# Wv loaded through a second queue, row tiles 0 to 3 in a row, paired turns and nine warm-up products, in an eight-core transformer layer on Trainium2

## The chip, the cores and the metric

The program runs on the eight cores of one Trainium2 chip, each with the same code and its own sixteen graphs. The metric is device microseconds of the slowest core. A core has the engines PE (matrix products, with weight loads), DVE (vector work), ACT (activations and copies), POOL (further elementwise work) and SP, which here only issues transfers. SP and ACT each have a queue of their own for transfers; all bytes are moved by the core's 16 DMA engines.

## The reference

The layer works on `x` of 128 graphs with 64 nodes and 512 features, masked by an adjacency matrix, with 8 heads and a hidden width of 2048:

```python
nx = _layernorm(x, ln1_g, ln1_b)
q = (nx @ Wq + bq).reshape(B, S, HEADS, HEAD_DIM)
k = (nx @ Wk + bk).reshape(B, S, HEADS, HEAD_DIM)
v = (nx @ Wv + bv).reshape(B, S, HEADS, HEAD_DIM)
scores = jnp.einsum('bqhd,bkhd->bhqk', q, k) / np.sqrt(HEAD_DIM)
scores = jnp.where(adj_mask[:, None, :, :], scores, NEG)
attn = jax.nn.softmax(scores, axis=-1)
out = jnp.einsum('bhqk,bkhd->bqhd', attn, v).reshape(B, S, H)
out = out @ Wo + bo
x = x + out
nx = _layernorm(x, ln2_g, ln2_b)
mlp = jax.nn.gelu(nx @ W1 + b1, approximate=False) @ W2 + b2
return x + mlp
```

## The kernel before

A core has 1024 rows: eight row tiles of 128 rows, in two big tiles of 512 rows (`TILES`, `SL` = 4 row tiles each). Every fp32 product is made of three products of halves: an operand is cut into a high part (a copy to a shorter format, on ACT: `cut_hi` for weights, `hi_zT` for rows) and a low part (the rest, on POOL or DVE: `cut_lo`, `lo_zT`); PE multiplies high by low, high by high and low by high.

There is no scheduler: each engine has its instructions written out in order, and semaphores join them. For row tile m the path is: SP loads the rows; DVE makes the statistics (`row_stats`, `mean_and_variance`); POOL makes `rstd` (`norm_power`); DVE makes `z` (`normalise`); PE transposes it in four blocks (`turn`); ACT, for m = 0 DVE, applies the layer norm's scale and shift (`full_zT`, `full_zT0`); ACT makes the high part, DVE the low part. `turn` writes to two banks of PSUM by turns, and waits for the `full_zT` of the tile that used the bank before.

A *unit* is one output tile of 128 x 512: of V for a row tile, or of Q or K for a block of columns. It takes four chunks of the contraction, twelve matrix products. The units of the first big tile run in the order V 0 to 3 (`first_v`, with the next row tile's turn inside), Q, K; beside the K units PE turns row tiles 4 to 7 for the second big tile. Two banks take the units by turns, so a unit waits for ACT to have emptied the bank (`out_unit`) two units before. Then come `unit(1, 0)`, the first scores, and `unit(1, 1)`, which needs the low parts of all of row tiles 4 to 7.

At the start PE has no data, and runs products on the identity matrix that nobody reads: `WARM_UP[0]` of them ahead of `turn(0)`, in two groups, and `WARM_UP[1]` behind it, ahead of the first V product. One such product is two matmul rows in the trace. ACT's first own work is a table load, put before `table_probe`, and the copy of the turned layer norm vectors (`ln1_cols`) that `full_zT0` needs.

DVE's order at the start is: statistics of tile 0, statistics of tile 1, then `z` of tile 0. Quoted:

```python
row_stats(0)
mean_and_variance(0)
row_stats(1)
normalise(0)
```

The same 256 KB tile size holds for a row tile of `x` and for a chunk of Wv, Wq or Wk.

Of the kernel before, what the change touches and what calls it, by code (L numbers as in the profile page):

```python
# [29 lines left out]
KC = DIM // P  # L30
# [3 lines left out]
SL = 4  # L34
# [7 lines left out]
QK_DONE = [ORDER[i].index(UNITS - 1) + 1 for i in range(TILES)]  # L42
HIDDEN0 = TILES * UNITS
STASH = 8
WARM_UP = (9, 7)


STREAM = [("unit", n) for n in range(UNITS + SL + 1)] + [("project", 0)]
# [28 lines left out]
def build_program():  # L77
    nc = bass.Bass("TRN2", target_bir_lowering=False)

    def arg(name, shape, dt=FP32):  # L80
        return nc.dram_tensor(name, shape, dt, kind="ExternalInput").ap()
# [3 lines left out]
    Wq, Wk, Wv, Wo = (arg(n, [DIM, DIM]) for n in ("Wq", "Wk", "Wv", "Wo"))  # L85
# [12 lines left out]
    def chunked(w):  # L98
        return w.rearrange("(c p) n -> p c n", p=P)

    def row(v):
        return v.rearrange("(a n) -> a n", a=1).to_broadcast([P, v.shape[0]])

    ctx = ExitStack()
    with ctx:
# [3 lines left out]
        def sem(name):  # L109
            return ctx.enter_context(nc.semaphore(name))  # L110
# [27 lines left out]
        def split_weight(name, slot, shape, lo_slot):  # L138

            return (at(name + "_hi", slot, shape, F32R), at(name + "_lo", lo_slot, shape, F32R),  # L140
                    at(name + "_raw", lo_slot, shape))

        square = [P, KC, DIM]
        wv = split_weight("wv", 0, square, 4)
# [88 lines left out]
        wv_loaded = [sem(f"wv_loaded{c}") for c in range(KC)]  # L233
# [70 lines left out]
        def weight_chunk(k):  # L304

            if k < 4 * KC:
                parts = (wv, wq, wk, wo)[k // KC]
                loaded = (wv_loaded + wq_loaded + wk_loaded + [wo_loaded] * KC)[k]
            elif k < 6 * KC:
                parts, loaded = w1[k // KC - 4], w1_loaded[k // KC - 4]  # L310
            else:
                c = k - 6 * KC
                return [t[:, :] for t in w2[c]], w2_loaded[c]
            return [t[:, k % KC, :] for t in parts], loaded

        V_CHUNK, Q_CHUNK, K_CHUNK, O_CHUNK, W1_CHUNK, W2_CHUNK = 0, KC, 2 * KC, 3 * KC, 4 * KC, 6 * KC
# [13 lines left out]
        def turned(m):  # L330

            return ps_zT[:, :, :] if m % 2 == 0 or m >= SUBS else ps_pT[:, :, :]
# [28 lines left out]
        def ln_cols(m):  # L361

            if m < SUBS:
                return ln1_cols[:, 0:KC], ln1_cols[:, KC:2 * KC]
            return g2_col, beta2_col
# [4 lines left out]
        @block.sync  # L370
        def _(sp):
            def load_x(n):
                sp.dma_start(rows[:, n, :], x_v[n, :, :]).then_inc(x_loaded[n], 16)

            def load_wv(c):
                sp.dma_start(wv[2][:, c, :], chunked(Wv)[:, c, :]).then_inc(wv_loaded[c], 16)

            def load_w1(g):
                sp.dma_start(w1[g][2][:, :, :], w1_v[g, :, :, :]).then_inc(w1_loaded[g], 16)

            def load_left(j):

                g = j % (PAIRS // 2)
                halves = ((0, 0), (1, 0), (1, 1)) if j < PAIRS // 2 else ((0, 0), (0, 1), (1, 0), (1, 1))
                for k, (f_half, k_half) in enumerate(halves):
                    sp.dma_start(left_raw[j][k][:, :, :], w1_quarter[f_half, k_half, g, :, :, :])\
                      .then_inc(left_loaded[j], 16)

            def load_w2(c):
                sp.dma_start(w2[c][2][:, :], w2_v[c, :, :]).then_inc(w2_loaded[c], 16)  # L390

            def load_square(parts, w, sems, c):
                sp.dma_start(parts[2][:, c, :], chunked(w)[:, c, :]).then_inc(sems[c], 16)

            load_x(0)
            load_x(1)
            for c in range(KC):
                load_wv(c)
            for n in range(2, SL):
                load_x(n)  # L400
            for c in range(KC):
                load_square(wq, Wq, wq_loaded, c)
            for c in range(KC):
                load_square(wk, Wk, wk_loaded, c)
            sp.dma_start(cols_sb[:, :], cols).then_inc(cols_loaded, 16)
            for n in range(SL, SUBS):
                load_x(n)
            sp.dma_start(bv_row[:, :], row(bv)).then_inc(bv_loaded, 16)
            sp.dma_start(adj_b[:, :, :], adj).then_inc(adj_loaded, 16)
            sp.dma_start(wo[2][:, :, :], chunked(Wo)).then_inc(wo_loaded, 16)  # L410
            sp.dma_start(bo_row[:, :], row(bo)).then_inc(bo_loaded, 16)
            sp.dma_start(b2_row[:, :], row(b2)).then_inc(b2_loaded, 16)
            load_w2(0)
            load_w2(1)

            sp.wait_ge(unit_done, UNITS + ORDER[1].index(K0 - 1) + 1)
            load_w1(0)
            sp.wait_ge(unit_done, UNITS + QK_DONE[1])
            load_w1(1)

            sp.wait_ge(unit_done, HIDDEN0 + KC)
            load_left(0)
            sp.wait_ge(s_done, SUBS)
            for c in range(2, 6):
                load_w2(c)
            sp.wait_ge(pv_done, SUBS)
            for c in range(6, 8):
                load_w2(c)
            sp.wait_ge(unit_done, HIDDEN0 + PAIRS)
            load_left(1)  # L430
            sp.wait_ge(masked, SUBS)
            sp.wait_ge(o_done, SUBS)
            for c in range(8, 10):
                load_w2(c)
            load_left(2)
            for c in range(10, FC):
                load_w2(c)

            sp.wait_ge(p4_done, 2)
            load_left(3)  # L440
            sp.wait_ge(p4_done, 4)
            load_left(4)
            sp.wait_ge(p4_done, 6)
            load_left(5)
            load_left(6)
            sp.wait_ge(p4_done, 8)
            load_left(7)
            for n in range(SUBS):
                sp.wait_ge(out_ready, n + 1)
                sp.dma_start(out_v[n, :, :], rows[:, n, :]).then_inc(out_stored, 16)  # L450
            sp.wait_ge(out_stored, 16 * SUBS)
# [139 lines left out]
        def _(act):  # L591
            def cut_hi(k):

                (hi, _, raw), loaded = weight_chunk(k)
                act.wait_ge(loaded, 16)
                act.activation(hi, raw, ACT.Copy).then_inc(w_hi_ready, 1)  # L596

            def full_zT(m):

                _, _, full = transposed_rows(m)  # L600
                g_col, beta_col = ln_cols(m)
                act.wait_ge(zT_done, m + 1)
                if m == 1:
                    act.wait_ge(ln1_ready, 1)
                if m == SUBS:
                    act.wait_ge(cols_loaded, 16)
                    act.wait_ge(unit_done, UNITS)
                for c in range(KC):
                    act.activation(full[:, c, :], turned(m)[:, c, :], ACT.Identity, bias=beta_col[:, c:c + 1],  # L609
                                   scale=g_col[:, c:c + 1]).then_inc(zT_full_ready, 1)  # L610

            def hi_zT(m):
                hi, _, full = transposed_rows(m)
                if m == 0:
                    act.wait_ge(zT_full_first, KC)
                else:
                    act.wait_ge(zT_full_ready, KC * m)
                act.activation(hi, full, ACT.Copy).then_inc(zT_hi_ready, 1)  # L618
# [90 lines left out]


            act.dma_start(ln1_rows[:, :], ln1).then_inc(ln1_loaded, 16)
            act.wait_ge(consts_set, 2)
            act.activation(table_probe[:, :], neg_half[:, :], ACT.Copy)
            act.wait_ge(ln1_turned, 1)
# [25 lines left out]
                out_unit(0, Q0 + c)  # L740
            for c in range(KC):
                out_unit(0, K0 + c)
                full_zT(SL + c)
                hi_zT(SL + c)
                cut_hi(O_CHUNK + c)

            out_unit(1, 0)
            out_unit(1, 1)
# [413 lines left out]
        def _(pe):  # L1162
# [65 lines left out]
            def turn(m):  # L1228

                pe.wait_ge(z_ready, m + 1)  # L1230
                if m == 2:
                    pe.wait_ge(zT_full_first, KC)
                elif m > 2:
                    full = m - 1 if m < SUBS else m
                    pe.wait_ge(zT_full_ready, KC * (full - 1))
                for c in range(KC):
                    ins = pe.transpose(turned(m)[:, c, :], normed(m)[:, c * P:(c + 1) * P], ident[:, :])  # L1237
                ins.then_inc(zT_done, 1)
# [166 lines left out]
            pe.wait_ge(consts_set, 3)  # L1405
            warm_up(WARM_UP[0] - 3)
            pe.wait_ge(ln1_loaded, 16)
            pe.transpose(ps_o[:, 0, 0:2 * KC], ln1_rows[:, :], ident[0:2 * KC, 0:2 * KC]).then_inc(ln1_turned, 1)
            warm_up(3)
            turn(0)  # L1410
            warm_up(WARM_UP[1])
            first_v(0, 1)
# [4 lines left out]
                unit(0, u)  # L1417
            for c in range(KC):
                unit(0, K0 + c)
                turn(SL + c)  # L1420

            unit(1, 0)
            scores(0)
# [96 lines left out]
```

## Time and profile before

| | us |
|---|---|
| time, median of 3 runs | 295.15 (295.04 to 295.86) |
| time of the profiled execution | 295.34 |
| span of its slowest core (core 1) | 293.7 |
| spans of the eight cores | 292.2 to 293.7 |
| PE busy on core 1 | 285.1 (97%) |
| DVE, ACT, POOL busy on core 1 | 168.6, 147.0, 156.7 |

The span runs from a core's first instruction to its last; the time is 1.64 us more than the slowest span. PE is busy nearly throughout, except at the start, where its rows are in good part warm-up products, which count as busy too. A busy share is an average over stages; the rows below are of two short stretches, 0 to 17 us and 49 to 54 us.

### The profile page before, as it was taken

What the parts mean: (1) busy time and instruction counts of PE and PEld (TensorE: products, weight loads), DVE (VectorE), ACT (ScalarE), POOL (GpSimd) and SP (SyncE); (2) the same over time, 40 slices, a digit from 0 to 9 for tenths busy, and PEclk for the clock granted to TensorE, in tenths of its full rate; (3) what the DMA queues carried; (4) which work ended last, traced back from release to release, by engine and by line L of the source; (5) the groups of instructions that cost most, each with busy time, mean ns of one, the idle gap of its engine ahead of it and who ended that gap; (6) DMA issues with size and microseconds to landing.
All of it is one profiled execution on the core that took longest, in us unless ns stands there. A gap on an engine that the chain in (4) does not pass through costs nothing.

```text
span 293.7 us, 5346 instructions; the slowest of 8 cores (292.2 to 293.7 us)
## 1 busy us (share of the span) xinstructions
PE 285.1 (97%) x1745; PEld 231.0 (79%) x1745; DVE 168.6 (57%) x264; ACT 147.0 (50%) x281; POOL 156.7 (53%) x128
## 2 busy tenths in 40 slices
PE   6799999999999999999999999999999999999995
PEld 5677888777877877778777888888888888888884
DVE  3747631575584647876689746574855644332233
ACT  2676369341376466658878527514235443333230
POOL 1634964891026005977850795998989995000000
PEclk9899999999999999999999999999999999999999
DMA  5999100004004000071488003040645300000003
GB/s 142 320 304 252 43 0 3 0 2 145 0 3 144 2 0 2 3 200 52 130 216 225 4 0 98 14 127 17 147 142 143 145 0 0 2 0 1 0 2 143
DMA packets 16299, 23.31 MB, mean 79 GB/s; under 512 B 1416, under 2 KB 8720, under 8 KB 16272
## 3 DMA queue, kind: packets, MB, share of 16 engines
q1 hardware_dynamic: 16256, 22.96, 26.9%
q8 instruction: 15, 0.25, 0.3%
q14 instruction: 12, 0.10, 0.1%
q10 hardware_dynamic: 16, 0.00, 0.0%
HBM read 20.86 MB, written 2.10 MB: 78 GB/s over the span
## 4 chain that ended last, share of the span: by engine, by line
PE 89%; ACT 5%; DMA 2%; issue 2%; SPq 0%; DVE 0%; ACTq 0%; DVEq 0%
PE ps_unit L1165 14%; PE ps_unit L1167 13%; PE ps_unit L1166 13%; PE ps_o L1167 5%; PE ps_o L1165 5%; PE ps_o L1166 5%; PE ps_pair L1165 5%; PE ps_pair L1167 4%; PE ps_pair L1166 4%; ACT zT_full L609 3%; PE ps_unit L1224 3%; PE ps_pT L1165 2%; DMA wv_raw<-Wv 2%; PE ps_pT L1167 2%; PE ps_pT L1166 2%
## 5 line engine op out<-in xcount | busy, mean ns | idle before, releaser
L471 POOL TENSOR_TENSOR w_lo<-w_raw,w_hi 128x512 fp32r<-128x512 f32 x24 | 33.1, 1403 | 16.9 <-ACT w_hi L596 16.9
L490 POOL TENSOR_TENSOR left_raw<-left_raw,left_raw 128x512 f32<-128x512 f32 x24 | 34.7, 1454 | 13.5 <-DVE T_lo L990 9.6
L969 DVE TENSOR_TENSOR h_lo<-h,h_hi 128x512 fp32r<-128x512 f32 x24 | 23.8, 991 | 21.9 <-ACT h_hi L688 21.7
L513 POOL TENSOR_TENSOR left_part<-left_raw,left_part 128x512 fp32r<-128x512 f32 x20 | 27.3, 1394 | 7.7 <-ACT left_part L699 7.7
L688 ACT ACTIVATE h_hi<-h 128x512 fp32r<-128x512 f32 x23 | 14.6, 633 | 29.3 <-PE ps_o L1167 28.4
L465 POOL TENSOR_TENSOR rstd<-var_eps,neg_half 128x1 f32<-128x1 f32 x16 | 10.5, 660 | 34.7 <-DVE var_eps L888 34.7
L1165 PE MATMUL ps_o<-w_lo,h_hi 128*128 128x512 f32 x64 | 24.9, 389 | 0.0
L1167 PE MATMUL ps_o<-w_hi,h_lo 128*128 128x512 f32 x64 | 24.9, 389 | 0.0
L1166 PE MATMUL ps_o<-w_hi,h_hi 128*128 128x512 f32 x64 | 24.9, 389 | 0.0
L676 ACT ACTIVATE h<-h,cols_sb 128x512 f32<-128x512 f32 x16 | 11.4, 715 | 23.9 <-DVE h L1005 23.9
L699 ACT ACTIVATE left_part<-left_raw 128x512 fp32r<-128x512 f32 x20 | 11.6, 622 | 15.8 <-POOL left_raw L490 15.8
L969 DVE TENSOR_TENSOR h_lo<-snap,h_hi 128x512 fp32r<-128x512 f32 x8 | 5.9, 743 | 17.1 <-ACT h_hi L688 17.1
L910 DVE TENSOR_TENSOR zT_lo<-zT_full,zT_hi 128x512 fp32r<-128x512 f32 x8 | 6.2, 774 | 16.4 <-ACT zT_hi L618 16.4
L1166 PEld LDWEIGHTS ps_o<-w_hi,h_hi 128*128 128x128 f32 x64 | 12.0, 188 | 2.5
L1167 PEld LDWEIGHTS ps_o<-w_hi,h_lo 128*128 128x128 f32 x64 | 12.0, 188 | 2.5
L1165 PEld LDWEIGHTS ps_o<-w_lo,h_hi 128*128 128x128 f32 x64 | 12.0, 188 | 2.5
L881 DVE BATCH_NORM_STATS2 stats<-rows 128x6 f32<-128x512 f32 x16 | 11.1, 691 | 5.0 <-DMA rows<-x 4.1
L596 ACT ACTIVATE w_hi<-w_raw 128x512 fp32r<-128x512 f32 x24 | 13.8, 624 | 0.0
L609 ACT ACTIVATE yT_full<-ps_zT,cols_sb 128x128 f32<-128x128 f32 x32 | 12.0, 462 | 2.5 <-PE ps_zT L1237 2.4
L1165 PE MATMUL ps_unit<-zT_lo,wk_hi 128*128 128x512 f32 x32 | 13.2, 413 | 0.0
L1165 PE MATMUL ps_pair<-w_lo,h_hi 128*128 128x512 f32 x32 | 12.8, 399 | 0.3 <-DVE h_lo L969 0.2
L1165 PE MATMUL ps_unit<-zT_lo,wq_hi 128*128 128x512 f32 x32 | 12.8, 400 | 0.2 <-ACT v L626 0.2
(186 smaller groups left out, 818.1 us busy)
## 6 DMA issues: line engine op xcount, KB each, us to landing
left_raw<-W SPq DMA_DIRECT2D x28, 256.0 KB, 4.7
w_raw<-W SPq DMA_DIRECT2D x16, 256.0 KB, 6.6
rows<-x SPq DMA_DIRECT2D x8, 256.0 KB, 8.5
w_raw<-W SPq DMA_DIRECT2D x2, 1024.0 KB, 6.0
out<-rows SPq DMA_DIRECT2D x8, 256.0 KB, 2.2
wv_raw<-Wv SPq DMA_DIRECT2D x4, 256.0 KB, 7.2
wq_raw<-Wq SPq DMA_DIRECT2D x4, 256.0 KB, 8.2
wk_raw<-Wk SPq DMA_DIRECT2D x4, 256.0 KB, 8.7
```

The source lines that it names most:

```text
L471: pool.tensor_tensor(lo, raw, hi.bitcast(FP32), ALU.subtract).then_inc(w_ready_pool, 1)
L490: pool.tensor_tensor(out[:, :, :], a[:, :, :], b[:, :, :], sign).then_inc(left_sums, 1)
L513: pool.tensor_tensor(lo[:, :, :], raw[:, :, :], hi[:, :, :].bitcast(FP32), ALU.subtract)\
L596: act.activation(hi, raw, ACT.Copy).then_inc(w_hi_ready, 1)
L609: act.activation(full[:, c, :], turned(m)[:, c, :], ACT.Identity, bias=beta_col[:, c:c + 1], scale=g_col[:, c:c + 1]).then_inc(zT_full_rea ...
L676: ins = act.activation(h_rows(r), h_rows(r), ACT.Gelu, bias=b1_col[:, c:c + 1])
L688: act.activation(h_hi[:, r % 2, :], h_rows(r), ACT.Copy).then_inc(late_h_hi_ready, 1)
L699: act.activation(hi[:, :, :], raw[:, :, :], ACT.Copy).then_inc(left_hi_ready, 1)
L969: dve.tensor_tensor(h_lo[:, q % 2, :], h_rows(q), h_hi[:, q % 2, :].bitcast(FP32), ALU.subtract)\
L1165: pe.matmul(ps, lhs_hi, rhs_lo, start=start, stop=False, skip_group_check=adds_on)
L1166: pe.matmul(ps, lhs_hi, rhs_hi, start=False, stop=False, skip_group_check=adds_on)
L1167: return pe.matmul(ps, lhs_lo, rhs_hi, start=False, stop=stop, skip_group_check=adds_on)
```

## The change

Three things are edited. The four issues that load Wv go from SP's queue to ACT's, directly behind the load of the layer norm vectors; SP then issues row tiles 0 to 3 without a break. PE turns row tiles 4 and 5 together behind the first K unit, and 6 and 7 together behind the third, and ACT's work on them is grouped in the same way, with the copies of Wo behind the second and the fourth K output. Behind `turn(0)` stand nine warm-up products in place of seven.

```diff
-WARM_UP = (9, 7)
+WARM_UP = (9, 9)
...
             load_x(0)
             load_x(1)
-            for c in range(KC):
-                load_wv(c)
             for n in range(2, SL):
                 load_x(n)
...
             act.dma_start(ln1_rows[:, :], ln1).then_inc(ln1_loaded, 16)
+            for c in range(KC):
+                act.dma_start(wv[2][:, c, :], chunked(Wv)[:, c, :]).then_inc(wv_loaded[c], 16)
             act.wait_ge(consts_set, 2)
...
             for c in range(KC):
                 out_unit(0, K0 + c)
-                full_zT(SL + c)
-                hi_zT(SL + c)
-                cut_hi(O_CHUNK + c)
+                if c % 2 == 0:
+                    for m in range(SL + c, SL + c + 2):
+                        full_zT(m)
+                        hi_zT(m)
+                else:
+                    cut_hi(O_CHUNK + c - 1)
+                    cut_hi(O_CHUNK + c)
...
             for c in range(KC):
                 unit(0, K0 + c)
-                turn(SL + c)
+                if c % 2 == 0:
+                    turn(SL + c)
+                    turn(SL + c + 1)
```

SP's queue at the start of the program, before: two row tiles, four chunks of Wv, two row tiles, then Wq and Wk.

```order
1 L373 DMA rows<-x 128x512 x2
2 L376 DMA wv_raw<-Wv 128x512 x4
3 L373 DMA rows<-x 128x512 x2
4 L393 DMA wq_raw<-Wq 128x512 x4
5 L393 DMA wk_raw<-Wk 128x512 x4
```

And now (the line numbers shift by a few, since lines were removed above):

```order
1 L373 DMA rows<-x 128x512 x4
2 L390 DMA wq_raw<-Wq 128x512 x4
3 L390 DMA wk_raw<-Wk 128x512 x4
4 L400 DMA cols_sb<-cols 128x32
5 L373 DMA rows<-x 128x512 x4
```

The four chunks of Wv are gone from between the row tiles. ACT's order at the start now; before, the row of `wv_raw` was not there, and the others stood in the same order:

```order
1 L706 DMA ln_rows<-ln 8x128
2 L708 DMA wv_raw<-Wv 128x512 x4
3 L710 ACTIVATE table_probe<-neg_half 128x1
4 L712 ACTIVATE ln_cols<-ps_o 128x8
5 L591 ACTIVATE wv_hi<-wv_raw 128x512
6 L613 ACTIVATE zT_hi<-zT_full 128x4x128
```

The four issues stand ahead of everything that ACT computes. ACT's order beside the K units of the first big tile, before (`kT` is the output of a K unit, `v_66` that of `unit(1, 0)`):

```order
28 L633 ACTIVATE kT_63<-ps_unit,cols_sb 128x512
29 L609 ACTIVATE zT_full<-ps_pT,ln_cols 128x128 x4
30 L618 ACTIVATE zT_hi<-zT_full 128x4x128
31 L596 ACTIVATE wo_hi<-wo_raw 128x512
32 L633 ACTIVATE kT_63<-ps_unit,cols_sb 128x512
33 L609 ACTIVATE zT_full<-ps_zT,ln_cols 128x128 x4
34 L618 ACTIVATE zT_hi<-zT_full 128x4x128
35 L596 ACTIVATE wo_hi<-wo_raw 128x512
36 L633 ACTIVATE kT_63<-ps_unit,cols_sb 128x512
37 L609 ACTIVATE zT_full<-ps_pT,ln_cols 128x128 x4
38 L618 ACTIVATE zT_hi<-zT_full 128x4x128
40 L626 ACTIVATE v_66<-ps_unit 128x512
```

And now:

```order
30 L628 ACTIVATE kT_63<-ps_unit,cols_sb 128x512
31 L591 ACTIVATE wo_hi<-wo_raw 128x512 x2
32 L628 ACTIVATE kT_63<-ps_unit,cols_sb 128x512
33 L604 ACTIVATE zT_full<-ps_zT,ln_cols 128x128 x4
34 L613 ACTIVATE zT_hi<-zT_full 128x4x128
35 L604 ACTIVATE zT_full<-ps_pT,ln_cols 128x128 x4
36 L613 ACTIVATE zT_hi<-zT_full 128x4x128
37 L628 ACTIVATE kT_63<-ps_unit,cols_sb 128x512
38 L591 ACTIVATE wo_hi<-wo_raw 128x512 x2
39 L621 ACTIVATE v_66<-ps_unit 128x512
```

The high part of the last turned row tile stood directly ahead of the last copy of Wo and of `v_66`; now the fourth K output and two copies of Wo stand between.

## Rows read from the trace of the kernel before

**Rows 1.** Spans and mean granted clock of two cores.

```profile
core 1: 293.7 us, clock 0.994
...
core 6: 293.1 us, clock 1.000
```

**Rows 2.** Timeline of PE on core 1: start, length, instructions, [idle before <-releaser].

```profile
16.36 0.60 PE L1237 MATMUL ps_zT<-ident,z 128*128 128x128 f32 x4
...
52.38 0.69 PE L1252 MATMUL ps_pair<-kT,qT 64*64 64x64 f32 x32
53.25 0.47 PE L1165 MATMUL ps_unit<-zT_lo,wq_hi 128*128 128x512 f32 x1 [0.17 <-ACT v L626]
```

**Rows 3.** Timeline of DVE and PE on core 6, the same columns.

```profile
6.59 0.55 DVE L895 TENSOR_SCALAR z<-rows,moments,rstd 128x512 f32<-128x512 f32 x1 [0.16 <-POOL rstd L465]
...
8.16 3.19 PE L1402 MATMUL ps_unit<-ident 128*128 128x128 f32 x14
...
15.78 0.63 PE L1237 MATMUL ps_zT<-ident,z 128*128 128x128 f32 x4
...
51.81 0.69 PE L1252 MATMUL ps_pair<-kT,qT 64*64 64x64 f32 x32
```

**Rows 4.** Timeline of core 1, 0 to 11 us; ACTq and SPq are issues.

```profile
1.06 0.54 ACTq L711 DMA_DIRECT2D ln_rows<-ln  x1
1.07 0.84 SPq L373 DMA_DIRECT2D rows<-x  x2
...
1.70 1.28 ACT L713 ACT_TABLE_LOAD   x1 [1.70 <-POOL neg_half L457]
...
4.07 0.69 DVE L881 BATCH_NORM_STATS2 stats<-rows 128x6 f32<-128x512 f32 x1 [4.07 <-DMA rows<-x]
...
5.26 0.69 DVE L881 BATCH_NORM_STATS2 stats<-rows 128x6 f32<-128x512 f32 x1
...
6.12 0.55 DVE L895 TENSOR_SCALAR z<-rows,moments,rstd 128x512 f32<-128x512 f32 x1 [0.16 <-POOL rstd L465]
...
7.28 1.73 PE L1402 MATMUL ps_unit<-ident 128*128 128x128 f32 x14
...
9.31 0.63 ACT L596 ACTIVATE wv_hi<-wv_raw 128x512 fp32r<-128x512 f32 x1 [4.00 <-DMA wv_raw<-Wv]
...
10.72 0.48 PE L1224 MATMUL ps_unit<-wv_hi,zT_hi 128*128 128x512 f32 x1 [1.71 <-ACT zT_hi L618]
```

**Rows 5.** Windows of core 1: length, busy per engine, granted clock, DMA share, GB/s.

```profile
0.00:2.75 2.75, 0.81 (x4) 0.84 (x5) 0.00 (x0) 1.05 (x1) 0.73 (x7) 1.00 0.20 58
2.75:4.25 1.50, 1.50 (x9) 1.50 (x9) 0.18 (x1) 0.43 (x2) 0.00 (x0) 1.00 1.31 256
4.25:5.50 1.25, 1.25 (x7) 1.00 (x7) 1.03 (x4) 0.18 (x1) 0.04 (x1) 1.00 0.00 0
5.50:7.00 1.50, 0.75 (x8) 0.59 (x7) 1.24 (x4) 0.00 (x0) 0.51 (x1) 1.00 0.72 265
...
12.00:16.00 4.00, 3.94 (x11) 3.09 (x11) 3.27 (x6) 2.04 (x6) 3.25 (x3) 0.57 1.01 335
```

**Rows 6.** Windows of core 6, the same columns.

```profile
0.00:2.75 2.75, 0.81 (x4) 0.84 (x5) 0.00 (x0) 1.02 (x1) 0.74 (x7) 1.00 0.01 1
2.75:4.25 1.50, 1.50 (x9) 1.50 (x9) 0.00 (x0) 0.47 (x2) 0.00 (x0) 1.00 0.97 366
4.25:5.50 1.25, 1.25 (x6) 1.00 (x6) 0.86 (x2) 0.18 (x1) 0.00 (x0) 1.00 0.76 207
```

**Rows 7.** Timeline of ACT and DVE on core 1 at the seam.

```profile
51.56 0.63 ACT L618 ACTIVATE zT_hi<-zT_full 128x512 fp32r<-128x512 f32 x1
52.10 0.61 ACT L596 ACTIVATE wo_hi<-wo_raw 128x512 fp32r<-128x512 f32 x1
52.62 0.58 ACT L626 ACTIVATE v<-ps_unit 128x512 f32<-128x512 f32 x1
...
52.30 0.69 DVE L910 TENSOR_TENSOR zT_lo<-zT_full,zT_hi 128x512 fp32r<-128x512 f32 x1 [2.52 <-ACT zT_hi L618]
```

More of the change, by code:

```diff
@@ L373, in load_x @@
                 sp.dma_start(rows[:, n, :], x_v[n, :, :]).then_inc(x_loaded[n], 16)
-            def load_wv(c):
-                sp.dma_start(wv[2][:, c, :], chunked(Wv)[:, c, :]).then_inc(wv_loaded[c], 16)
             def load_w1(g):
```

## The prediction

> **What bounds the kernel now.** I read the cores first, then the first 17 us in order of time, then the transfers, then the seam at 52 us. The cores differ by up to 1.5 us in span, and the kernel's time is that of the slowest, core 1 [rows 1]; the profiled time of 295.34 us is 1.64 us more than its span, and 0.19 us above the median of the three runs (295.15).
>
> The difference is made early. On core 1 the third turn, `turn(2)`, begins at 16.36 us and the first scores at 52.38 [rows 2]; on core 6 at 15.78 and 51.81 [rows 3]. From `turn(2)` to the scores that is 36.02 and 36.03 us, and from the scores to the end of the span 241.3 us on both (293.7 - 52.38, 293.1 - 51.81) [rows 1 to 3]. So with S the start of `turn(2)` on the slowest core, time = S + 36.0 + 241.3 + 1.64, and the change can act on S, and on the seam within the 36.0 us (the paired turns). Behind the scores PE is the bound and nothing is edited.
>
> What sets S: the reader is to follow DVE on core 1 [rows 4]. The statistics of row tile 0 begin when it lands (4.07), those of tile 1 at 5.26, then `z` for tile 0 at 6.12. DVE keeps that order, so `normalise(0)` stands behind the statistics of tile 1. From this `z` to `turn(2)` core 6 takes 15.78 - 6.59 = 9.19 us and core 1 16.36 - 6.12 = 10.24 [rows 2 to 4]. Core 1's extra 1.05 us has a name: ACT sat 4.00 us until the first chunk of Wv landed at 9.31, PE then stood still for 1.71 us after its warm-up products and began the V products at 10.72 [rows 4], and in 12 to 16 us its granted clock was 0.57, near the lower of its two levels (1.2 of 2.4 GHz) [rows 5].
>
> **The change, part by part.**
>
> *Wv on ACT's queue.* Four issues leave SP's queue and stand behind the `ln1` issue on ACT, ahead of the table load and `table_probe`. One issue on ACT takes 0.54 us, so the first Wv issue begins at about 1.65 and the fourth ends at about 3.9 [rows 4]. Behind them on ACT wait the table load of 1.28 us and the copy of the `ln1` columns, which would come at about 5.5 [rows 4]. DVE needs those columns only after `turn(0)`, behind which the warm-up products began at 7.28; nearly 2 us cover this, so the issues themselves cost nothing. If the cover were gone, they would cost at most their 2.2 us.
>
> *What SP's queue loses.* Row tiles 2 and 3 now go out straight behind 0 and 1, and Wq behind them. The first 2 MB hold the same tiles as before, so Wq and all behind it keep their place.
>
> *What the new queue takes from the rows.* No row of before has two loaded queues: ACT's carried 4 KB. Lower bound: the row tiles keep their times. Upper bound: from Wv's first byte on, SP's queue gets half. The nearest row speaks for the upper one: with one queue the 16 DMA engines were already busy for 0.97 of 2.75 to 4.25 us on core 6, at 366 GB/s [rows 6]; more than that must be taken from somebody. Now the bytes. A tile is 262 KB (128 x 512 x 4 bytes). Core 1 moved 58 x 2.75 = 160 KB by 2.75, and 160 + 384 = 544 KB by 4.25 [rows 5]; so tile 0 was complete at 3.15, and DVE began 0.92 us later; tile 1 was complete at 4.17, by the same lag usable at 5.09, only 0.17 us before DVE asked for it [rows 4]. Any delay of tile 1 beyond that reaches `z` in full.
>
> With half shares, Wv's first byte comes about 0.58 us behind that of tile 0, as its issue does. On core 1 that is at about 2.75; tile 1 is then complete when 2 x 524 - 160 = 888 KB have moved. The transfers of this core stood still from 4.25 to 5.50 (0 GB/s) and went on at 265 [rows 5]: 5.50 + 344 / 265 = 6.80, usable at 7.72; with 0.86 us from the statistics to `z`, `z` starts at 8.58 and S = 8.58 + 9.2 = 17.8. Without the standstill, at 256 GB/s: complete at 5.59, `z` at 7.37, S = 16.6. On core 6, where bytes flow from about 2.75, Wv joins at about 3.33, when 215 KB have moved; 833 KB are reached at 5.6 (552 KB by 4.25, 811 by 5.50), `z` starts at 7.4, and S = 16.6 [rows 6]. Two of three cases meet at 16.6; I take that, and keep 15.5 (rows not slowed, below) and 17.8 for the range.
>
> The Trainium skill's page "DMA: Bandwidth & Descriptors" ("Issuing engines are not separate DMA queues") says that transfers issued from several engines run on the same 16 DMA engines and interleave, so that only the issuing sequencer's time is saved. The busy share of 0.97 with one queue agrees; no run here shows two loaded queues. By that rule alone the sum is the one just made, and the rival without slowing falls away.
>
> *What Wv gains.* Its first chunk no longer stands behind 524 KB of rows, so the 9.31 of core 1 should become 6 to 7 us, ahead of `zT_hi`. That removes core 1's extra 1.05 us: the 9.2 used above already contains it.
>
> *Two more warm-up products.* Seven products are 14 matmul rows: 1.73 us on core 1, 3.19 on core 6 [rows 3, 4]. Two more cost 0.49 or 0.91 us of PE. On core 1 the wait for `zT_hi` (1.71 us) hides them. On core 6 nothing idle follows, but the V products behind them wait for the low parts of Wv; between 0 and 0.9 I take 0.2 on S, so S = 16.8.
>
> *Paired turns.* The transposes are the same in number, so PE saves little. What goes is a wait: `unit(1, 1)` began at 53.25, 0.87 us after the scores and with 0.17 us idle [rows 2], because it needs the low part of the last turned tile, which DVE wrote from 52.30 for 0.69 us, that is until 52.99 [rows 7]. The row names ACT's `v`, but the unit's own wait is on `zT_ready`. In the new order that tile's `zT_hi` stands ahead of the last K output and two copies of Wo. ACT does the same work without idle up to 52.62, so the new `zT_hi` starts about 52.62 - 0.54 - 0.58 - 0.52 - 0.52 = 50.5 instead of 51.56 (0.54 and 0.52 from start to start of these rows, 0.58 for an output), and the low part ends at 51.9, a microsecond before it is asked for [rows 7]. Without the wait the unit follows the scores after their own length, 0.69 us, or a little sooner, as rows on PE overlap: 0.2 us gained, and 0.3 with two changes fewer from products to transposes. Bounds: 0 (another wait takes its place; the nearest is the last K output, now ending at 51.6 against scores at about 52.3) and 0.45.
>
> *Sum:* 16.8 + 36.0 - 0.3 + 241.3 + 1.64 = 295.4 us.
>
> **The rivals.**
>
> 1. *The rows keep their time* (the queues do not take from each other early, or Wv comes too late to matter). For it: tile 0 has a head start of 0.58 us. Against: the busy share of 0.97. Core 1 loses its 1.05 us (6.12 + 9.2 = 15.3), core 6 stays at 15.8 or gains a few tenths: S = 15.3 to 15.8, 293.9 to 294.4 us, say 294.3.
>
> 2. *Slower: a late `z` lets PE's clock fall.* If `z` starts 1.3 to 2.5 us later, PE stands that much longer ahead of `turn(0)`. On core 1 a pause of 1.71 us stood ahead of the granted clock of 0.57 [rows 4, 5], and its path was 1.05 us longer than core 6's. With this on top of 16.6 to 17.3, or with the standstill in full, S is 17.7 to 18.2: 296.3 to 296.8, say 296.5. It decides from S = 17.4 on, that is when `z` starts after about 8.2 us on any core.
>
> 3. *The start does not change*: some core still gets its first Wv chunk late, and only the pairs count: 295.34 - 0.3 = 295.0.
>
> **How the numbers follow.** Chances: forecast 0.45 (its own range 294.9 to 296.3), rival 1 0.27, rival 2 0.18, rival 3 0.10. What a measurement of this kernel can tell from no change is about 0.3%, so faster means under 294.26 and slower over 296.04. Under 294.26 lies a little over half of rival 1 and a low tail of the forecast: 0.18. Over 296.04 lie rival 2 (0.17) and the part of the forecast in which the standstill comes whole (0.10): 0.27. The rest is 0.55. The range goes from the middle of rival 1 to the top of rival 2: 294.2 to 296.8.
>
> **What would show it.** Right: the statistics of tile 1 wait for a transfer (now they do not), `z` for tile 0 starts at 7 to 8 us on the slower cores, `wv_hi` starts before `zT_hi` on all of them, and `unit(1, 1)` follows the scores after 0.6 to 0.7 us. Wrong: `z` at 6.1 to 6.6 as now (rival 1), a granted clock near 0.5 between 8 and 16 us (rival 2), or a step from `turn(2)` to the scores that is not shorter by about 0.1 or, to the next unit, by 0.3. The prediction fails as a whole if the cores no longer share one length behind the scores, 241.3 us.

## The result, and the profile after

| | before | after |
|---|---|---|
| median (10 runs each, side by side) | 295.57 us (295.04 to 297.20) | 297.87 us (296.22 to 299.48) |
| ratio, with its 95% interval | | 1.0076 (1.0056 to 1.0095) |
| time of the profiled execution | 295.34 | 297.84 |
| span of its slowest core | 293.7 (core 1) | 296.3 (core 3) |

The changed kernel is 0.8% slower; 295.4 had been forecast. Here and below, executions in which a whole die ran at a lower clock and took some 20 to 40 us longer, and one of 299.76 us in experiment 6, are left out. Two of the eight cores (span, mean granted clock), to be held against [rows 1]:

```profile
core 3: 296.3 us, clock 0.988
...
core 5: 293.8 us, clock 1.000
```

The spans now reach from 292.7 to 296.3, where they lay within 1.5 us of each other before. The line numbers moved by a few: the copies `wv_hi` are L591, the V products L1225, the turns L1238. ACT on core 3, in order of time (start, length, instruction, [idle before <- what ended it]), to be held against [rows 4]:

```profile
1.65 1.86 ACTq L708 DMA_DIRECT2D wv_raw<-Wv  x4
...
7.50 0.63 ACT L591 ACTIVATE wv_hi<-wv_raw 128x512 fp32r<-128x512 f32 x1 [2.18 <-DMA wv_raw<-Wv]
9.45 0.63 ACT L613 ACTIVATE zT_hi<-zT_full 128x512 fp32r<-128x512 f32 x1 [1.32 <-DVE zT_full L905]
10.01 0.63 ACT L591 ACTIVATE wv_hi<-wv_raw 128x512 fp32r<-128x512 f32 x1
11.44 0.63 ACT L591 ACTIVATE wv_hi<-wv_raw 128x512 fp32r<-128x512 f32 x1 [0.80 <-DMA wv_raw<-Wv]
13.38 0.63 ACT L591 ACTIVATE wv_hi<-wv_raw 128x512 fp32r<-128x512 f32 x1 [1.31 <-DMA wv_raw<-Wv]
```

The last row is the one to look at. The first chunk of Wv does come early, ahead of `zT_hi`, but the third and the fourth are now waited for, and the fourth starts at 13.38. On the eight cores it starts at 12.5 to 13.8, each time after 0.7 to 1.6 us of waiting for the transfer. Before, the last three copies ran in a row on every core and waited for nothing; the first of the three began at 9.4 to 10.5 us, the last about 1.0 later. On core 1 before:

```profile
10.37 1.66 ACT L596 ACTIVATE wv_hi<-wv_raw 128x512 fp32r<-128x512 f32 x3
```

PE on core 3 after:

```profile
7.19 0.63 PE L1238 MATMUL ps_zT<-ident,z 128*128 128x128 f32 x4 [0.64 <-DVE z L896]
7.65 2.17 PE L1403 MATMUL ps_unit<-ident 128*128 128x128 f32 x18
10.34 0.47 PE L1225 MATMUL ps_unit<-wv_hi,zT_hi 128*128 128x512 f32 x1 [0.51 <-ACT zT_hi L613]
...
12.21 0.47 PE L1225 MATMUL ps_unit<-wv_hi,zT_hi 128*128 128x512 f32 x1 [0.74 <-ACT wv_hi L591]
14.16 0.77 PE L1225 MATMUL ps_unit<-wv_hi,zT_hi 128*128 128x512 f32 x1 [1.47 <-ACT wv_hi L591]
14.72 1.91 PE L1225 MATMUL ps_unit<-wv_hi,zT_lo 128*128 128x512 f32 x4
...
18.99 1.05 PE L1238 MATMUL ps_zT<-ident,z 128*128 128x128 f32 x4
...
55.35 0.69 PE L1253 MATMUL ps_pair<-kT,qT 64*64 64x64 f32 x32
```

The V unit starts sooner than on core 1 before (10.34 against 10.72 [rows 4]) and then stops twice inside, for 0.74 and 1.47 us, each time behind a `wv_hi`. `turn(2)` starts at 18.99, where core 1 had 16.36 [rows 2]. The terms of the sum are now 18.99 + 36.36 + 240.95 + 1.54 = 297.84 (in order: S, from there to the scores, from the scores to the end, and from the span to the time). The windows of core 3 (length, busy time of PE, PEld, DVE, ACT, POOL, granted clock, share of the DMA engines, GB/s) show the second thing:

```profile
8.00:13.00 5.00, 3.43 (x24) 2.60 (x22) 3.46 (x9) 1.96 (x4) 3.41 (x4) 1.00 0.95 286
13.00:15.00 2.00, 0.84 (x2) 0.78 (x3) 0.88 (x2) 1.62 (x5) 0.98 (x2) 0.54 0.99 310
15.00:19.00 4.00, 4.00 (x11) 2.93 (x11) 2.40 (x6) 1.61 (x4) 0.91 (x1) 0.50 1.02 310
19.00:23.00 4.00, 3.89 (x17) 3.05 (x16) 0.52 (x1) 2.67 (x7) 0.00 (x0) 0.88 0.98 258
```

PE stood still for 1.16 of the 2 us from 13 to 15, and its granted clock fell to the lower of its two levels, where it stayed until about 20: the four products of `wv_hi` by `zT_lo` took 1.91 us there. Core 5 had much the same waits (0.74 and 1.26 us), its last `wv_hi` even 0.1 us later (13.47), and kept the clock; there the four took 1.08. Its window of 13 to 15 us, and its PE:

```profile
13.00:15.00 2.00, 0.76 (x3) 0.69 (x4) 0.80 (x2) 1.53 (x4) 1.29 (x2) 1.00 1.05 335
...
14.24 0.47 PE L1225 MATMUL ps_unit<-wv_hi,zT_hi 128*128 128x512 f32 x1 [1.26 <-ACT wv_hi L591]
14.55 1.08 PE L1225 MATMUL ps_unit<-wv_hi,zT_lo 128*128 128x512 f32 x4
...
16.90 0.60 PE L1238 MATMUL ps_zT<-ident,z 128*128 128x128 f32 x4
```

From the last `wv_hi` to `turn(2)` the five cores whose granted clock stayed at 1.00 took 3.4 to 3.9 us, and cores 1, 2 and 3, whose clock fell, 4.6 to 5.6. The chain of work that ended last, on core 3, begins with the fourth issue of Wv and its transfer (start, length, what):

```profile
3.00 10.30 DMA wv_raw<-Wv
13.38 0.64 ACT wv_hi L591
14.16 5.03 PE ps_unit L1225 x11
```

The transfers (issuing queue, count, size, median us from issue to landing), before on core 1 and after on core 3:

```profile
rows<-x SPq DMA_DIRECT2D x8, 256.0 KB, 8.5
...
wv_raw<-Wv SPq DMA_DIRECT2D x4, 256.0 KB, 7.2
wq_raw<-Wq SPq DMA_DIRECT2D x4, 256.0 KB, 8.2
```

```profile
rows<-x SPq DMA_DIRECT2D x8, 256.0 KB, 10.2
...
wv_raw<-Wv ACTq DMA_DIRECT2D x4, 256.0 KB, 8.4
wq_raw<-Wq SPq DMA_DIRECT2D x4, 256.0 KB, 11.0
```

All three take longer from issue to landing; for Wq that is in part because it is now issued 2.3 us sooner. The second queue brought no more bytes: the rate is 286 to 310 GB/s from 8 to 19 us, and was 335 from 12 to 16 us with one loaded queue [rows 5]. It shares out the same engines in another way. Behind the scores and in the paired turns things went as foreseen or better. PE and DVE on core 6, after, to be held against [rows 3] and [rows 7]:

```profile
51.86 0.69 PE L1253 MATMUL ps_pair<-kT,qT 64*64 64x64 f32 x32
52.48 0.50 PE L1166 MATMUL ps_unit<-zT_lo,wq_hi 128*128 128x512 f32 x1
...
50.81 0.69 DVE L911 TENSOR_TENSOR zT_lo<-zT_full,zT_hi 128x512 fp32r<-128x512 f32 x1 [1.42 <-ACT zT_hi L613]
...
54.28 0.76 DVE L935 TENSOR_TENSOR probs<-probs,rowmax 128x512 f32<-128x512 f32 x1
```

And core 6 before, the rows to set beside the second and the fourth:

```profile
52.71 0.47 PE L1165 MATMUL ps_unit<-zT_lo,wq_hi 128*128 128x512 f32 x1 [0.21 <-ACT v L626]
...
54.23 1.17 DVE L934 TENSOR_TENSOR probs<-probs,rowmax 128x512 f32<-128x512 f32 x1
```

`unit(1, 1)` follows the scores after 0.62 us, not 0.90, with no idle time. On DVE the subtraction of the row maximum takes 0.76 us, not 1.17.

### The profile page after: what moved, and what is told of

Its sections match the earlier page's. It is cut to its first block, busy times and chain, and to the rows that moved or that the text cites. A ratio compares the mean times of both kernels' runs of the same rounds, so it can differ in the third digit from the quotient of the medians.

```text
span 296.3 us, 5354 instructions; the slowest of 8 cores (292.7 to 296.3 us)
## 1 busy us (share of the span) xinstructions
PE 287.2 (97%) x1749; PEld 232.9 (79%) x1749; DVE 166.5 (56%) x264; ACT 147.8 (50%) x281; POOL 156.0 (53%) x128
## 4 chain that ended last, share of the span: by engine, by line
PE 93%; DMA 3%; ACT 1%; ACTq 1%; issue 0%; DVE 0%; DVEq 0%
PE ps_unit L1166 15%; PE ps_unit L1168 14%; PE ps_unit L1167 14%; PE ps_o L1168 5%; PE ps_o L1167 5%; PE ps_o L1166 5%; PE ps_pair L1166 5%; PE ps_pair L1168 4%; PE ps_pair L1167 4%; PE ps_unit L1225 4%; DMA wv_raw<-Wv 3%; PE ps_pT L1168 2%; PE ps_pT L1167 2%; PE ps_pT L1166 2%; PE ps_zT L1238 2%; PE ps_o L1278 2%
## 5 line engine op out<-in xcount | busy, mean ns | idle before, releaser
L683 ACT ACTIVATE h_hi<-h 128x512 fp32r<-128x512 f32 x23 | 14.6, 634 | 29.3 <-PE ps_o L1168 28.4
L671 ACT ACTIVATE h<-h,cols_sb 128x512 f32<-128x512 f32 x16 | 11.5, 719 | 23.8 <-DVE h L1006 23.8
L694 ACT ACTIVATE left_part<-left_raw 128x512 fp32r<-128x512 f32 x20 | 11.6, 623 | 15.7 <-POOL left_raw L485 15.7
L911 DVE TENSOR_TENSOR zT_lo<-zT_full,zT_hi 128x512 fp32r<-128x512 f32 x8 | 5.5, 693 | 18.3 <-ACT zT_hi L613 18.3
L591 ACT ACTIVATE w_hi<-w_raw 128x512 fp32r<-128x512 f32 x24 | 13.8, 624 | 0.0
```

What stands on the lines that cost most here:

```text
L683: act.activation(h_hi[:, r % 2, :], h_rows(r), ACT.Copy).then_inc(late_h_hi_ready, 1)
L694: act.activation(hi[:, :, :], raw[:, :, :], ACT.Copy).then_inc(left_hi_ready, 1)
```

## The experiments

All were timed beside the kernel before, on the same chip. The theories: **W**, Wv's last chunks land late, because on ACT's queue they share the engines with the rows and with Wq; **Z**, the second row tile lands late and `z` with it, as the prediction had it; **U**, two more warm-up products cost PE time. S is the start of `turn(2)`.

**1. Wv back on SP's queue** (pairs and nine products kept), run in two sessions.

```diff
+            for c in range(0, KC):
+                load_wv(c)
...
-            for c in range(KC):
-                act.dma_start(wv[2][:, c, :], chunked(Wv)[:, c, :]).then_inc(wv_loaded[c], 16)
```

> The changed kernel with the four Wv issues back on SP's queue; paired turns and nine products stay. Three theories of where the time after the change went. W: Wv's last two chunks land late, because ACT's queue shares the DMA engines with rows, Wq and Wk; V0 waits for them and PE's clock falls in the pause. Z: the second row tile lands late and delays z of tile 0. U: the two more warm-up products cost. W and Z: the start is that of before, only the pairs count, so 0.4 to 0.7 us faster than before (0.998). U: 0.5 to 1 us slower than before.

> The first experiment's kernel again (Wv on SP's queue behind row tiles 0 and 1, paired turns, nine products), beside the same kernel with seven products, to settle the nine. Theory W (Wv's last chunks are late only when ACT's queue carries them): 294.0 to 294.4 us, ratio about 0.997, faster than the kernel before, no wait of wv_hi on Wv from 9.4 us on, turn(2) at 14.5 to 15.8 on all cores. Theory U (two more products cost PE time): 0.5 to 0.9 us slower than its twin with seven.

Measured: 294.16 us both times, ratios 0.9972 (0.9960 to 0.9984) and 0.9977 (0.9961 to 0.9993). S is 14.6 to 15.7 on all cores of both profiles, and no core's clock falls. Core 0, the slowest of the first:

```profile
10.48 1.66 ACT L596 ACTIVATE wv_hi<-wv_raw 128x512 fp32r<-128x512 f32 x3
...
15.72 0.63 PE L1241 MATMUL ps_zT<-ident,z 128*128 128x128 f32 x4
```

The three copies run in a row again. The move of Wv, and it alone, turns a kernel that is 0.25% faster than before into one that is 0.8% slower. No version was faster; that of experiment 5, with two products less, is as fast.

**2. Wv on ACT's queue alone**, without the pairs and with seven products.

```diff
-            for c in range(KC):
-                load_wv(c)
...
+            for c in range(KC):
+                act.dma_start(wv[2][:, c, :], chunked(Wv)[:, c, :]).then_inc(wv_loaded[c], 16)
```

> The kernel before with the four Wv issues on ACT's queue and nothing else. W: slower than before by more than the whole change, 2.5 to 3.2 us, since the gain of the pairs is missing; wv_hi of the last chunk starts at 13 to 14 us. Z: slower by as much as z is late, 0.3 to 1 us. U: as before, within 0.5 us.

Measured: 298.73 us, ratio 1.0141 (1.0106 to 1.0176). The whole loss is in this part. The slowest core, 5, waits longest, and its S is 20.16:

```profile
15.43 0.63 ACT L594 ACTIVATE wv_hi<-wv_raw 128x512 fp32r<-128x512 f32 x1 [3.46 <-DMA wv_raw<-Wv]
```

**3. `z` first**: in the changed kernel DVE makes `z` of tile 0 ahead of the statistics of tile 1, so that a late second row tile cannot hold it up.

```diff
-            row_stats(1)
             normalise(0)
+            row_stats(1)
```

> The changed kernel with DVE's order turned so that z of tile 0 no longer stands behind the statistics of tile 1. Z: z of tile 0 starts about 1.2 us after its statistics on every core and the time falls by 0.5 to 1 us. W: V0 still waits for Wv's last chunk until 13 to 14 us and the time stays within 0.3 us of the changed kernel's.

Measured: 298.02 us, ratio 1.0101 (1.0068 to 1.0134). `z` starts at 5.8 to 6.6 on all cores, as before the change, and nothing is won. Core 5, the slowest:

```profile
6.35 0.55 DVE L896 TENSOR_SCALAR z<-rows,moments,rstd 128x512 f32<-128x512 f32 x1 [0.81 <-POOL rstd L460]
...
14.23 0.63 ACT L591 ACTIVATE wv_hi<-wv_raw 128x512 fp32r<-128x512 f32 x1 [3.31 <-DMA wv_raw<-Wv]
15.57 0.63 ACT L591 ACTIVATE wv_hi<-wv_raw 128x512 fp32r<-128x512 f32 x1 [0.70 <-DMA wv_raw<-Wv]
```

Z is refuted as the main cause of the loss; that it has a smaller part is seen in experiment 6.

**4. Filling the pauses**: six products on the identity matrix, read by nobody, ahead of the third and of the fourth high-by-high product of the first V unit, to hold the clock while it waits.

```diff
+FILL = 6
...
+                    if t == 0 and lhs == rhs and c > 1:
+                        fill(FILL)
```

> The changed kernel with six more products on the identity matrix ahead of the third and of the fourth V0 product that waits for a Wv chunk, so that PE is not idle in these pauses. It tells the wait from the clock. If the slowest cores owe most to the fallen clock, the clock stays at 1.0 on all cores to 24 us and the time falls to 296.0 to 296.8 us; if the wait itself is nearly all, it stays at 297.3 to 298.2.

Measured: 298.08 us, ratio 1.0101 (1.0066 to 1.0136), from 296.6 to 299.4 us. Inconclusive on the price of the clock. The clock was held on all cores of the profile and S came to 16.6 to 18.3; but the fill took its own time, as on core 3:

```profile
12.86 1.50 PE L1211 MATMUL ps_o<-ident 128*128 128x128 f32 x12
14.11 0.48 PE L1233 MATMUL ps_unit<-wv_hi,zT_hi 128*128 128x512 f32 x1
14.43 1.50 PE L1211 MATMUL ps_o<-ident 128*128 128x128 f32 x12
15.69 0.48 PE L1233 MATMUL ps_unit<-wv_hi,zT_hi 128*128 128x512 f32 x1
...
13.35 0.63 ACT L592 ACTIVATE wv_hi<-wv_raw 128x512 fp32r<-128x512 f32 x1 [1.21 <-DMA wv_raw<-Wv]
```

The last chunk was cut by 14.0, and its product stood behind 1.50 us of fill. In two of the five runs the clock of the slowest core fell all the same, to a mean of 0.989 and 0.994, and that core had a span of 297.8 us.

**5. Seven products** (pairs kept, Wv on SP's queue), in two sessions.

```diff
-WARM_UP = (9, 9)
+WARM_UP = (9, 7)
```

> The paired turns alone: Wv on SP's queue, seven warm-up products. The kernel with pairs and nine products took 294.16 us, 0.28% under before. If all of that is the pairs, this one takes the same, 294.0 to 294.4. If the two products carry part of it (a pause of PE ahead of V0 covered), it takes 294.5 to 294.9. If they cost, 293.7 to 293.9.

> The same with seven warm-up products behind turn(0): only the paired turns are left of the change. Theory W: 294.5 to 294.8 us, ratio 0.998, the 0.5 us of the pairs, and now and then a run above 296 in which one core's clock falls in the pause that nine products would have covered. Theory U: 293.5, faster than the twin with nine. If both kernels agree within 0.3 us, the two products are worth nothing either way.

Measured: 294.60 us, ratio 0.9995 (0.9971 to 1.0020), and 294.45 us, ratio 0.9971 (0.9958 to 0.9983). In the second session the kernel of experiment 1 ran beside it, at 294.16 us and 0.9977. The two agree within 0.3 us, so the two products are worth nothing either way that these runs can tell. In the first session 3 of 11 runs were over 296, with one late core, in the second none of 9 was over 294.7; with nine products 2 of 23 were over 295.5. Whether nine make such runs rarer stays open.

**6. One chunk, and two chunks, on ACT's queue**, the others on SP's, behind row tiles 0 and 1. The edit for two chunks (for one, the ranges are cut at 1):

```diff
+            for c in range(2, KC):
+                load_wv(c)
...
-            for c in range(KC):
+            for c in range(0, 2):
                 act.dma_start(wv[2][:, c, :], chunked(Wv)[:, c, :]).then_inc(wv_loaded[c], 16)
```

> Pairs and nine products; only Wv's first chunk on ACT's queue, the other three on SP's behind the second row tile as before. W: the last chunk lands as before, at about 10 us, no wait of V0 grows; the time is that of the kernel with Wv on SP's queue, 293.9 to 294.4 us, or a little better as the first chunk comes early on all cores. If any second loaded queue costs by making z late (Z), 294.6 to 295.2.

> The changed kernel with Wv's first two chunks on ACT's queue and the last two on SP's, behind row tiles 0 and 1 and ahead of 2 and 3. Theory W: the last two chunks stand ahead of Wq again, so no wv_hi waits for Wv after 10.5 us; the second row tile still shares the engines, so z is late by some tenths on several cores as with one chunk: 295.5 to 296.2 us, ratio 1.001 to 1.004. The rival that any Wv on ACT's queue is the loss: nearer to the changed kernel, 297 and more.

Measured: with one chunk 295.93 us, ratio 1.0019 (1.0001 to 1.0036); with two, in another session, 294.66, ratio 0.9992 (0.9977 to 1.0007). One chunk came out above what either theory had expected, two below it, and why one should be worse than two stays open. In neither does any of the last three `wv_hi` wait for more than 0.15 us, so W is gone. Z is there on four of the eight cores of the first profile and five of the second; one chunk, core 2:

```profile
6.62 0.69 DVE L886 BATCH_NORM_STATS2 stats<-rows 128x6 f32<-128x512 f32 x1 [1.01 <-DMA rows<-x]
7.23 0.53 DVE L900 TENSOR_SCALAR z<-rows,moments,rstd 128x512 f32<-128x512 f32 x1
```

So Z exists: `z` comes 0.4 to 0.8 us later on these cores than the statistics of tile 0 would let it. That it makes up what is left of the loss against experiment 1 is not shown: the slowest core of the one-chunk profile, core 3, has its `z` in time (6.55) and loses 0.8 us behind the scores (241.7 to the end against 240.9), where PE waits for a low part from DVE. Either number of chunks on ACT's queue brings Z; it takes the last ones there to bring W.

**7. Wq held back** until all of Wv has landed, Wv on ACT's queue as in the change; and the same with `cols` loaded ahead of the hold. The first has the wait alone; the edit of the second:

```diff
+            sp.dma_start(cols_sb[:, :], cols).then_inc(cols_loaded, 16)
+            sp.wait_ge(wv_loaded[KC - 1], 16)
             for c in range(KC):
                 load_square(wq, Wq, wq_loaded, c)
             for c in range(KC):
                 load_square(wk, Wk, wk_loaded, c)
-            sp.dma_start(cols_sb[:, :], cols).then_inc(cols_loaded, 16)
```

> The changed kernel, but SP waits for Wv's last chunk before it issues Wq. W: the last chunk lands at 9 to 11 us, the waits of V0 shrink below 0.5 us each, and the time falls to 295 to 296 us, 1.5 to 2.5 us under the changed kernel; if Wq then comes too late for the first Q unit, part of this is lost at 25 us. Z: the row tiles go out as now, z is as late as now, and the time stays at 297 to 298 us.

> The kernel that holds Wq back until all of Wv has landed, with the 16 KB load of cols moved ahead of the hold. In that kernel some cores lost up to 1.7 us between turn(2) and the scores, and there DVE sat 4 to 5 us waiting for cols, with the low part of row tile 3 behind it. If cols is what was late: turn(2) to the scores is 35.9 on all cores, the wait on cols is gone, the slowest core is the one with the latest z (turn(2) at about 16.1), and the time is 16.1 + 276.85 + 1.57 = 294.5 us, ratio 0.998. The rival, that Wq itself is late for the Q units: the 36.4 to 37.7 stay on some cores and the time stays at 295.0.

Measured: 295.01 us, ratio 1.0001 (0.9984 to 1.0019), and with `cols` ahead 294.53, ratio 0.9995 (0.9975 to 1.0014). With Wq out of its way, Wv is in time on every core: its last copies wait 0.5 us at most, S is 14.6 to 16.1 in the first and 14.7 to 16.5 in the second. This one line takes the ratio from 1.0076 back to 1.0001, some three quarters of the way to experiment 1, and it leaves Wv on ACT's queue: what delayed Wv was not that queue, but what SP's queue carried beside it. The first kernel lost time elsewhere, up to 1.7 us from `turn(2)` to the scores. Core 2, DVE and PE:

```profile
23.70 0.41 DVE L1042 TENSOR_SCALAR cols_sb<-cols_sb 128x4 f32<-128x4 f32 x1 [5.37 <-DMA cols_sb<-cols]
24.02 0.68 DVE L912 TENSOR_TENSOR zT_lo<-zT_full,zT_hi 128x512 fp32r<-128x512 f32 x1
...
24.85 1.17 PE L1226 MATMUL ps_unit<-wv_hi,zT_lo 128*128 128x512 f32 x4 [1.48 <-DVE zT_lo L912]
```

I first read this as Wq being late for the Q units. It is 16 KB of `cols`, behind Wk on the same queue; `zT_lo` of row tile 3 stood behind it on DVE. With `cols` ahead of the hold that wait is gone, and from `turn(2)` to the scores it is 35.9 us on all cores:

```profile
18.69 0.16 DVE L1042 TENSOR_SCALAR cols_sb<-cols_sb 128x4 f32<-128x4 f32 x1
```

**8. Wq held back for half of Wv** (its second chunk).

```diff
+            sp.wait_ge(wv_loaded[1], 16)
             for c in range(KC):
                 load_square(wq, Wq, wq_loaded, c)
```

> The changed kernel, with Wq's first issue held until Wv's second chunk has landed (not the fourth). Theory W: between the changed kernel and the one that holds Wq for all of Wv: the last wv_hi waits less (it comes at 11 to 12.5 us instead of 12.5 to 13.8), Wq is in time for the Q units on all cores (turn(2) to scores 35.9 everywhere), and the time is 294.5 to 296. A rival, that Wv is late because ACT's issues are slow or its queue is slow by itself: the last wv_hi stays at 12.5 to 13.8 and the time at 297 to 298.

Measured: 294.57 us, ratio 0.9991 (0.9967 to 1.0015): as good as the full hold with `cols` ahead, without touching `cols`. Core 6, the slowest, has a late `z`, and its last three copies run in a row:

```profile
6.97 0.69 DVE L883 BATCH_NORM_STATS2 stats<-rows 128x6 f32<-128x512 f32 x1 [1.73 <-DMA rows<-x]
...
11.52 1.65 ACT L592 ACTIVATE wv_hi<-wv_raw 128x512 fp32r<-128x512 f32 x3
```

The versions of experiments 6 to 8, with some or all of Wv on ACT's queue but in time, have medians 0.4 us or more above experiment 1. Except with one chunk, their intervals overlap with its own, so the 0.4 is not clear of noise. In the profiles of three of the five (two chunks, `cols` ahead, half a hold) the slowest core is one with a late `z`.

## Why the prediction was wrong

*The step that failed* is "What Wv gains". It asked when the first of Wv's four chunks would land, found 6 to 7 us, and went on with 9.2 us from `z` to `turn(2)`, as on a core of the kernel before where no chunk of Wv was late. But these 9.2 us contain a V unit that needs all four. After the change they are 9.6 to 10.3 us on the cores that kept their clock and up to 12.5 on core 3 (18.99 - 6.50). The prediction's own step on the rows held what was missing: with half the bytes each, Wv's 1049 KB are complete when 2098 KB have moved. By the rates of the kernel before that is at 10.7 us on core 1 and 10.4 on core 6, and with the 0.92 us that the prediction put from the last byte to its use, at 11.6 and 11.3. The fourth copy used to begin at 11.4 and 11.6 there: the question, if asked, would have shown a step without slack. The half was right while both queues were loaded: from 5.5 to 11.5 us ACT's queue moved 0.77 of 1.56 MB on core 3, and 48 to 53% on the eight cores. But it had a slow start (0.18 of 0.61 MB from 3.0 to 5.5 us on core 3) and a tail: 575 of its 592 packets lie before 12.0 us, and the last chunk landed at 13.30. What made the tail stays open. The sentence "Wq and all behind it keep their place" is where the thought stopped: the first 2 MB hold the same tiles as before, but before, Wv stood ahead of 2 row tiles and all of Wq, and now Wq's bytes run beside Wv's last chunks. Experiments 7 and 8 show it: with Wq held back, the last three copies wait 0.5 us at most.

The Trainium skill's "DMA: Bandwidth & Descriptors" ("Issuing engines are not separate DMA queues") was quoted for its rule that transfers from several engines interleave on the same 16 engines. The trace agrees: with both queues loaded the share of the DMA engines was 0.95 to 1.02, and the rate no higher than with one. The rule was then applied to the rows alone, the stream that was already there, and not to Wv, the stream that moved.

*The size of the loss.* On core 3 S is 2.2 us above the forecast and the way from there to the scores 0.7 (36.36 against 35.7), of which 0.4 is again the fallen clock: the cores that kept it have 35.9. Two pairs of cores of the profile price the clock. Cores 3 and 5 made their last `wv_hi` within 0.1 us of each other; core 3, whose clock fell, took 2.2 us more to `turn(2)`, and its span is 2.5 us longer. Cores 1 and 0 (13.73 and 13.82) differ by 1.5 us in the same way.

Over the ten runs 29 of 80 cores show a mean granted clock of 0.994 or less, against 32 of 736 for the kernel before in the four sessions beside the experiments, and 4 of 184 in the two of experiment 1. In each of the ten runs the slowest core is one of these. The slowest core that kept its clock has 294.38 us on the mean, against 292.69 in the first session of experiment 1: 1.7 us for the late data, as an estimate, since the kernel before was 0.4 us slower beside the change (295.57) than there (295.14). The rest, up to the mean of the ten runs (297.67 - 1.57 - 294.38, with 1.57 from span to time), is 1.7 us for the clock, an estimate too. That the late Wv starts both is shown by experiments 1, 7 and 8. That the pauses bring the clock down is read from the traces; the fill of experiment 4, with falls on 3 of 40 cores, could not price it.

*The late `z`* was right in kind and too large: on core 3 `z` came 2.05 us after the statistics of tile 0 began, as on the cores before, and on cores 2, 4 and 7, where the statistics of tile 1 waited for a transfer, `z` came 0.4 to 0.9 us later than the statistics of tile 0 would have let it (7.48 on the latest core); 1.3 to 2.5 had been reckoned. The S of 16.8 that this gave fell short of 18.99 by 2.2 us.

*Rival 2* named the right mechanism, a fall of PE's clock, in the wrong place. It was to come ahead of `turn(0)`, behind a late `z`; it came inside the V unit, behind a late Wv. Its 296.5 was still 1.4 us short. Core 4, with the latest `z`, did run slowly in the forecast place (`turn(0)` 1.09 us and the 18 warm-up rows 4.04, against 0.63 and 2.17 on core 3), though its granted clock reads 1.00 there; but three cores before had such lengths without a late `z`. Rival 1 needed a V unit that does not wait for Wv, and fell with that step. Rival 3 had a late chunk of Wv, but the first one, and no later than before.

*What held.* The four issues cost nothing that shows: `ln_cols` came at 5.14 on core 3. The first `wv_hi` came ahead of `zT_hi` on all cores. One length was shared behind the scores, 240.8 to 241.0 us on all eight cores. The pairs gave more than the 0.3 taken: on the cores that kept the clock `turn(2)` to the end is 276.7 to 276.9 us, against 277.3 to 277.5 before, about 0.5. Of that, 0.14 lies ahead of the scores (36.04 to 35.90), and some 0.25 is the wait ahead of `unit(1, 1)`. Whether the rest comes from the shorter subtraction on DVE is not shown. POOL's additions of `bo_row` used to begin at 53.56 on core 6, ahead of it, and now begin at 54.43, behind its start; no run tells this part apart. The two products cost nothing that can be measured (experiment 5), as bounded.

## What to carry to other kernels

A transfer that is moved to another queue is not ahead of what it leaves behind: its last byte has to be placed against everything that the old queue now starts earlier, and the consumer that needs all of its pieces decides, not the one that needs the first. When a stream has to be early and complete, keep it in order on one queue, or hold back the next large stream by one wait on it. And where PE pauses inside a unit, reckon a second price beside the pause, that of the clock behind it.

## What the runs showed of the hardware that was not expected

A second loaded queue got its half only after a start of some 2.5 us, and its last chunk landed well after nearly all of its bytes had moved: on core 3 ACT's queue had 0.18 of 0.61 MB from 3.0 to 5.5 us, 0.77 of 1.56 MB from there to 11.5, all but 17 of its 592 packets before 12.0, and the last chunk at 13.30. On the eight cores it could be cut only from 12.5 to 13.8 us on. In one queue behind two row tiles its copy started, without a wait, at 10.4 to 11.6.

Like pauses did not bring the same clock. Core 0 stood still for 1.74 us and core 7 for 1.34 ahead of the fourth product and kept 1.00, core 3 for 1.47 and went to 0.50; what decides stays open.

A DVE subtraction of the same form took 1.17 us in one order of the program and 0.76 in another, where POOL's work fell at a different time.
